# A graph layer in groups of 512 nodes: messages prepared one group further ahead on VectorE and ScalarE, and their low part placed before the bias addition

## The chip, the core and the metric

The kernel runs on one core of a Trainium2 chip. Its time is the device time of one execution in microseconds (us); the time before is the median of 3 runs.

The core has five engines that run side by side, each with a queue of its own in program order, and they wait for each other through semaphores: TensorE (PE in the profile; PEld is its loading of weights), VectorE (DVE), ScalarE (ACT), GpSimd (POOL), and SyncE (SP), which here only starts transfers. Groups of nodes pass through all of them like through a pipeline.

## What is computed

There are 50,000 nodes with 128 features each (x) and 25,000 edges sorted by their target node. Each edge makes a message from its source node and its own features, messages are summed by target, and each node goes through a small network, a residual addition and a layer norm:

```python
msg = jax.nn.relu(node_feat[src] + edge_attr)
agg = jax.ops.segment_sum(msg, dst, num_segments=node_feat.shape[0])
h = node_feat + agg
h = jax.nn.relu(h @ W1 + b1) @ W2 + b2
h = jax.nn.relu(h)
out = _layernorm(x + h)
```

W1 is 128 x 256 and W2 is 256 x 128, all in fp32.

## The kernel before

The nodes are cut into 98 groups of 512 (4 tiles of 128; the last group has 3 tiles of 112). The edges of a group lie in three windows of 128 edges, whose start is found at run time. A selection matrix (sel, one where an edge's target is a node of the group) turns the sum by target into matmuls on TensorE. So that these matmuls can run in a fast format of 32 bits (fp32r) and keep precision, each message is split into a high part (msg_hi, rounded) and a low part (msg_lo, the rest).

The way of one group g:

1. SyncE loads the edge features of the windows into `pre_msg` (`load_ea`, L483) and the nodes into `x_sb` (`load_x`, L478); GpSimd gathers the source rows into `x_src` (`start_gather`, L108), three indirect transfers for a group.
2. VectorE builds sel (`select`, L547) and adds the gathered rows to the edge features (`add_edge_attr`, L559, with its wait for the gather).
3. ScalarE makes msg_hi = relu(pre_msg) (`high_part`, L714).
4. VectorE makes msg_lo = relu(pre_msg) - msg_hi (`low_part`, L571).
5. TensorE turns x (`turn_x`, L812) and adds the messages on top of it in the same PSUM bank (`sum_messages`, L834); ScalarE copies this to `hT` (`copy_hT`, L724).
6. TensorE multiplies with W1 in two halves (`hidden_sum`, L859), ScalarE applies bias and relu to each (`hidden`, L730), TensorE multiplies with W2 (`output_sum`, L867).
7. VectorE adds the bias (`add_bias`, L589), applies relu and adds x (`add_x`, L601), and computes statistics (L608, L617), reciprocal and shift (L623, L628); ScalarE takes the square root (L735) and normalizes (`normalize`, L749); SyncE stores.

The order on each engine is written out by hand. In one turn g of the main loop:

- TensorE: `hidden_sum(g)`, `turn_x(g+1)`, `sum_messages(g+1)`, `output_sum(g)`. `sum_messages` waits for `msg_lo_ready` before its first matmul.
- VectorE: `add_bias(g)`, `low_part(g+2)`, `add_x(g)`, `reciprocal(g-2)`, statistics, `shifts(g-2)`, `select(g+3)`, `aggregate(g)`, `add_edge_attr(g+3)`. `add_bias(g)` waits for `h2_summed`, which the last matmul of `output_sum(g)` sets.
- ScalarE: `hidden(g)` twice, `deviation(g-2)`, `copy_hT(g+1)`, four tiles of `normalize(g-3)` with `high_part(g+2)` between the second and the third.
- GpSimd: the gathers of group g wait for `copy_hT(g - GATHER_AHEAD)`.
- SyncE: `load_x(g+5)`, `load_ea(g+EA_AHEAD)`, `store(g-4)`. `load_ea` of a group that reuses a buffer waits for the low part of the group that had it (EB buffers go round).

Of the kernel before, what the change touches and what calls it, by code (L numbers as in the profile page):

```python
# [35 lines left out]
FAR = float(1 << 20)  # L36


EB, XB, ZB, YB, SB = 6, 6, 6, 4, 4
X_FIRST, X_AHEAD = 2, 5  # L40
GATHER_AHEAD = 3
ACT_TILES = 1
EA_FIRST, EA_AHEAD = 2, 5

FIRST_CHUNKS = 5
SECOND = {1: (0, P0[1]), 2: (0, 128), 3: (0, 128), 4: (P0[2], 128)}
# [5 lines left out]
def partitions(g, c):  # L52
    return LP if g == c["LAST"] else 128


def tiles(g, c):
    return LT if g == c["LAST"] else T


def windows(g, c):  # L60
    return LK if g == c["LAST"] else K


def parts(g, c):

    return PARTS.get(g, [slice(0, windows(g, c))])
# [12 lines left out]
def loads_to(slot, g, first, c):  # L79

    return 16 * sum(len(NEXT) if i == 1 else windows(i, c) for i in range(slot, g + 1, EB) if i >= first)
# [333 lines left out]
def main_path(nc, x, pairs, edge_attr, out, c, sb, sem, checks):  # L415
# [57 lines left out]
    def inside(g):  # L473

        return 0 <= g < GROUPS
# [42 lines left out]
    def main_gpsimd(pool):  # L518
# [8 lines left out]
        for g in range(4, GROUPS):  # L527
            back = g - GATHER_AHEAD
            if inside(back):
# [16 lines left out]
    def main_vector(dve):  # L546
        def select(g):  # L547

            in_range, width = (c["node_in_last"], LT * LW) if g == LAST else (node_in_range, T * WP)
            n = windows(g, c)  # L550
            nc.vector.tensor_tensor(sel[:, g % EB, 0:n, 0:width], in_range[:, :, :].to_broadcast([128, n, width]),  # L551
                                    dst_of[:, g:g + 1, 0:n].rearrange("p a k -> p k a").to_broadcast([128, n, width]),
                                    ALU.is_equal).then_inc(sel_ready, 1)

        def edge_attr_there(g):

            dve.wait_ge(ea_loaded[g % EB], loads_to(g % EB, g, 0, c))

        def add_edge_attr(g, i=0):  # L559

            ks = parts(g, c)[i]
            if g < 4:
                edge_attr_there(g)
            if g < 4:
                dve.wait_ge(c["first_loaded"][2 * g + i], 16 * (ks.stop - ks.start))
            else:
                dve.wait_ge(xsrc_loaded[g % EB], loads_to(g % EB, g, 4, c))
            nc.vector.tensor_tensor(pre_msg[:, g % EB, ks, :], pre_msg[:, g % EB, ks, :], x_src[:, g % EB, ks, :],  # L568
                                    ALU.add).then_inc(sum_ready, 1)

        def low_part(g, i=0):  # L571

            ks = parts(g, c)[i]
            dve.wait_ge(msg_hi_ready, halves_to(g, c) + i + 1)
            nc.vector.scalar_tensor_tensor(msg_lo[:, g % EB, ks, :], pre_msg[:, g % EB, ks, :], 0.0,  # L575
                                           msg_hi[:, g % EB, ks, :].bitcast(FP32), ALU.max, ALU.subtract).then_inc(msg_lo_ready, 1)
# [8 lines left out]
        def add_bias(g):  # L585

            p, n = partitions(g, c), tiles(g, c)
            dve.wait_ge(h2_summed, g + 1)
            nc.vector.tensor_tensor(h2[0:p, g % 2, 0:n, :], h2_ps[g % 2][0:p, 0:n, :], b2_sb[0:p, :, :].to_broadcast([p, n, D]),  # L589
                                    ALU.add).then_inc(h2_ready, 1)  # L590
# [17 lines left out]
                last = nc.vector.bn_stats(stats[0:p, g % SB, t, :], z[0:p, g % ZB, t, :])  # L608
            last.then_inc(stats_ready, 1)

        def aggregate(g):
            p = partitions(g, c)
            dve.wait_ge(stats_ready, g + 1)
            for t in range(tiles(g, c)):
                if t == 1 and g >= 1 and inside(g + 3):
                    edge_attr_there(g + 3)
                last = nc.vector.bn_aggr(mean_var[0:p, g % SB, t, :], stats[0:p, g % SB, t, :])  # L617
            last.then_inc(var_ready, 1)

# [47 lines left out]
        add_x(1)  # L667
        statistics(1)
        select(4)
        aggregate(1)  # L670
        add_edge_attr(4)
        for g in range(2, LAST):
            add_bias(g)
            if inside(g + 2):
                low_part(g + 2)
            add_x(g)
            if inside(g - 2):
                reciprocal(g - 2)
            if g == LAST - 1:
                reciprocal(LAST - 2)  # L680
            statistics(g)
            if inside(g - 2):
                shifts(g - 2)
            if g == LAST - 1:
                shifts(LAST - 2)
            z_free(g + 1)
            if inside(g + 3):
                select(g + 3)
            aggregate(g)
            if inside(g + 3):  # L690
                add_edge_attr(g + 3)
            if g == CHECKED + 1:
                checks["set_general"](dve)
        add_bias(LAST)
# [13 lines left out]
    def main_scalar(act):  # L708
        def source_nodes(k):

            act.wait_ge(c["src_T_ready"], ORDER.index(k) + 1)
            nc.scalar.activation(src_of[:, :, k], src_ps[k], ACT.Copy).then_inc(c["src_of_ready"], 1)

        def high_part(g, i=0):  # L714

            ks = parts(g, c)[i]
            act.wait_ge(sum_ready, parts_to(g, c) + i + 1)
            nc.scalar.activation(msg_hi[:, g % EB, ks, :], pre_msg[:, g % EB, ks, :], ACT.Relu).then_inc(msg_hi_ready, 1)  # L718

        def copy_hT(g):  # L720

            p, n = partitions(g, c), tiles(g, c)
            act.wait_ge(hT_summed, g + 1)
            nc.scalar.activation(hT[:, 0:n, 0:p], sum_bank(g)[:, 0:n, 0:p], ACT.Copy).then_inc(hT_copied, 1)  # L724

        def hidden(g, h):

            p, n = partitions(g, c), tiles(g, c)
            act.wait_ge(h1_summed, g * HC + h + 1)
            nc.scalar.activation(h1T[:, h, 0:n, 0:p], h1T_ps[h][:, 0:n, 0:p], ACT.Relu, bias=b1_sb[:, h:h + 1]).then_inc(h1_ready, 1)  # L730

        def deviation(g):
            p, n = partitions(g, c), tiles(g, c)
            act.wait_ge(var_ready, g + 1)
            nc.scalar.activation(std[0:p, g % SB, 0:n], mean_var[0:p, g % SB, 0:n, 1], ACT.Sqrt, bias=eps_col[0:p, :]).then_inc(std_ready, 1)  # L735

        def y_free(g):

            if g >= YB:
                act.wait_ge(out_stored[g % YB], (g // YB) * 16)  # L740

        def normalize(g, t):

            p = partitions(g, c)
            if t == 0:
                act.wait_ge(shift_ready, g + 1)
            elif t == T - 1 and g < LAST - 3:
                y_free(g + 1)
            return nc.scalar.activation(y[0:p, g % YB, t, :], z[0:p, g % ZB, t, :], ACT.Identity,  # L749
                                        bias=shift[0:p, g % SB, t:t + 1], scale=rstd[0:p, g % SB, t:t + 1])  # L750

        high_part(0, 0)
        high_part(0, 1)
        act.wait_ge(c["starts_summed"], 1)
        nc.scalar.activation(c["starts_row"][:, :, 0:K].rearrange("a g k -> a k g"),
                             c["prep_ps"][0][0:1, 0:K * GROUPS].rearrange("a (k g) -> a k g", k=K),
                             ACT.Copy).then_inc(c["starts_row_ready"], 1)
        copy_hT(0)
        source_nodes(ORDER[0])
        hidden(0, 0)  # L760
        high_part(1)
        source_nodes(ORDER[1])
        hidden(0, 1)
        source_nodes(ORDER[2])
        copy_hT(1)
        hidden(1, 0)
        high_part(2, 0)
        hidden(1, 1)
        copy_hT(2)
        hidden(2, 0)  # L770
        high_part(3, 0)
        hidden(2, 1)
        deviation(0)
        copy_hT(3)
        high_part(4)
        for g in range(3, LAST):
            for h in range(HC):
                hidden(g, h)
            if inside(g - 2):
                deviation(g - 2)  # L780
            if inside(g + 1):
                copy_hT(g + 1)
            for t in range(T):
                if inside(g - 3):
                    last = normalize(g - 3, t)
                if t == 1 and inside(g + 2):
                    high_part(g + 2)
            if inside(g - 3):
                last.then_inc(y_ready, 1)
        deviation(LAST - 2)  # L790
        for h in range(HC):
            hidden(LAST, h)
        for t in range(T):
            if t == 3:
                deviation(LAST - 1)
            last = normalize(LAST - 3, t)
        last.then_inc(y_ready, 1)
        y_free(LAST - 1)
        normalize(LAST - 1, 0).then_inc(last_y_act_ready, 1)
        deviation(LAST)  # L800
        y_free(LAST)
        normalize(LAST, 0).then_inc(last_y_act_ready, 1)
# [490 lines left out]
```

## Time and profile before

| what | value |
|---|---|
| time, median of 3 runs (lowest, highest) | 476.75 us (476.61, 477.19) |
| span of the profiled execution, first to last instruction | 508.3 us |
| the profiled execution's own time beyond its span | not given |
| TensorE busy in the span | 469.2 us (92%) |
| VectorE busy | 409.9 us (81%) |
| ScalarE busy | 399.9 us (79%) |
| GpSimd busy | 320.8 us (63%) |
| moved by DMA | 90.89 MB, mean 179 GB/s |
| share of the chain that ended last, by engine | PE 87%, issue 5%, ACT 3%, DVE 2% |

The profiled execution is one run with the profiler's records switched on; the timed runs are others. Busy time counts instructions at work. An entry in square brackets behind an instruction of the timeline is the idle time of its engine just before it, and what ended it by the semaphores; "issue" stands for idle time that the profile puts down to nothing, "remote" or "another core or an unknown queue" for a release whose sender it did not find. Ends of matmuls are modelled, starts are recorded.

### The profile page before, as it was taken

Reading aid. Unit: us, or ns where it says so; the run is one execution under the profiler, and the core shown is the slowest. Engines: PE = TensorE matmul, PEld = TensorE weight load, DVE = VectorE, ACT = ScalarE, POOL = GpSimd, SP = SyncE. Lnnn points to the kernel's source line nnn. Section 1 sums busy time; section 2 is a strip of 40 time slices with the busy share of each in tenths; the row PEclk is TensorE's granted clock in tenths of the full one; section 3 lists DMA queues with packets and bytes.
Section 4 is the critical chain, followed back from the end, with each engine's and each line's share of the span. In section 5 each row is a group of like instructions: output and inputs, shape, how many; then the busy total and the mean of one; then the engine's idle time right before and its main releaser. Section 6 shows DMA issues by size and latency. Waiting matters only on the chain.

```text
span 508.3 us, 9923 instructions
## 1 busy us (share of the span) xinstructions
PE 469.2 (92%) x2959; PEld 360.2 (71%) x2959; DVE 409.9 (81%) x1539; ACT 399.9 (79%) x881; POOL 320.8 (63%) x315
## 2 busy tenths in 40 slices
PE   5879999999989999989998989989899989989994
PEld 3647777676776777767786767767677867767773
DVE  6567879788797887977887877878778878878885
ACT  2328988797888898877887877878778878878885
POOL 7566766666756676666766656656566666666713
PEclk9979999999999999999999999999999999999999
DMA  5644656655656566655666656657556666656613
GB/s 134 168 135 155 193 185 201 196 175 184 195 173 190 183 206 203 177 174 177 195 199 181 192 173 184 186 172 204 170 183 186 202 182 182 203 173 188 218 58 117
DMA packets 81930, 90.89 MB, mean 179 GB/s; under 512 B 13841, under 2 KB 52372, under 8 KB 81876
## 3 DMA queue, kind: packets, MB, share of 16 engines
q1 hardware_dynamic: 71874, 70.80, 43.3%
q0 software_dynamic: 9728, 19.46, 16.6%
q8 instruction: 23, 0.38, 0.3%
q14 instruction: 31, 0.25, 0.1%
q10 hardware_dynamic: 274, 0.00, 0.0%
HBM read 64.61 MB, written 25.60 MB: 177 GB/s over the span
## 4 chain that ended last, share of the span: by engine, by line
PE 87%; issue 5%; ACT 3%; DVE 2%; another core or an unknown queue 2%; DMA 1%; POOL 0%; SPq 0%; DVEq 0%
PE h_ps L867 33%; PE h1T_ps L859 32%; PE hT_ps L834 13%; PE hT_ps L812 8%; ACT h1T L730 1%; ACT y L749 1%; ACT hT L724 1%; DMA dst_next<-in_dst_dram 1%; ACT msg_hi L718 0%; DVE stats L608 0%; DVE z L601 0%; DVE h L589 0%; DVE before_in_row L288 0%; DVE row_holds L358 0%
## 5 line engine op out<-in xcount | busy, mean ns | idle before, releaser
L109 POOL DMA_INDIRECT x_src<-in_x_dram,src_of x287 | 306.5, 1068 | 165.7 <-ACT hT L724 91.6
L867 PE MATMUL h_ps<-w_sb,h1T 128*128 128x128 f32 x1564 | 195.3, 278 | 3.2 <-ACT h1T L730 3.1
L867 PEld LDWEIGHTS h_ps<-w_sb,h1T 128*128 128x128 f32 x1564 | 183.7, 193 | 5.0 <-ACT h1T L730 4.9
L859 PE MATMUL h1T_ps<-hT,w_sb 128*128 128x512 f32 x392 | 185.7, 596 | 1.6 <-ACT hT L724 1.1
L730 ACT ACTIVATE h1T<-h1T_ps,b_sb 128x512 f32<-128x512 f32 x196 | 128.8, 680 | 55.6 <-PE h1T_ps L859 30.8
L749 ACT ACTIVATE y<-z,shift,rstd 128x128 f32<-128x128 f32 x382 | 165.6, 481 | 1.4 <-DVE shift L628 1.3
L589 DVE TENSOR_TENSOR h<-h_ps,b_sb 128x512 f32<-128x512 f32 x98 | 67.4, 688 | 81.9 <-remote 37.6
L859 PEld LDWEIGHTS h1T_ps<-hT,w_sb 128*128 128x128 f32 x392 | 67.5, 192 | 49.3 <-issue 47.7
L834 PE MATMUL hT_ps<-sel,msg_hi 128*128 128x168 f32 (+1 forms) x281 | 72.9, 293 | 20.8 <-issue 20.8
L608 DVE BATCH_NORM_STATS2 stats<-z 128x6 f32<-128x128 f32 x391 | 85.3, 281 | 0.0
L812 PEld LDWEIGHTS hT_ps<-ident,x_sb 128*128 128x128 f32 (+1 forms) x375 | 46.9, 141 | 50.0 <-issue 49.6
L724 ACT ACTIVATE hT<-hT_ps 128x512 f32<-128x512 f32 (+1 forms) x95 | 56.5, 595 | 21.5 <-PE hT_ps L834 17.5
L834 PEld LDWEIGHTS hT_ps<-sel,msg_hi 128*128 128x128 f32 x281 | 53.7, 191 | 26.3 <-issue 26.3
L834 PE MATMUL hT_ps<-sel,msg_lo 128*128 128x168 f32 (+1 forms) x281 | 67.4, 275 | 0.0
L601 DVE SCALAR_TENSOR_TENSOR z<-h,x_sb 128x512 f32<-128x512 f32 x98 | 66.8, 682 | 0.1
L551 DVE TENSOR_TENSOR sel<-node_in_range,dst_of 128x528 fp32r<-128x528 f32 x95 | 66.6, 701 | 0.0
L718 ACT ACTIVATE msg_hi<-pre_msg 128x384 fp32r<-128x384 f32 (+1 forms) x99 | 50.9, 514 | 17.5 <-issue 14.0
L575 DVE SCALAR_TENSOR_TENSOR msg_lo<-pre_msg,msg_hi 128x384 fp32r<-128x384 f32 (+1 forms) x99 | 54.0, 546 | 3.3 <-ACT msg_hi L718 2.2
L812 PE MATMUL hT_ps<-ident,x_sb 128*128 128x128 f32 (+1 forms) x375 | 56.3, 272 | 0.0
L568 DVE TENSOR_TENSOR pre_msg<-pre_msg,x_src 128x384 f32<-128x384 f32 (+2 forms) x101 | 51.7, 512 | 4.6 <-issue 2.9
L834 PEld LDWEIGHTS hT_ps<-sel,msg_lo 128*128 128x128 f32 x281 | 53.9, 192 | 0.0
L617 DVE BATCH_NORM_AGGREGATE mean_var<-stats 128x2 f32<-128x6 f32 x391 | 36.4, 155 | 0.1
(115 smaller groups left out, 121.2 us busy)
## 6 DMA issues: line engine op xcount, KB each, us to landing
x_sb<-in_x_dram SPq DMA_DIRECT2D x97, 256.0 KB
out_dram<-y SPq DMA_DIRECT2D x97, 256.0 KB
pre_msg<-in_edge_attr_dram SPq DMA_DIRECT2D x292, 64.0 KB
x_src<-in_x_dram,src_of POOLq DMA_INDIRECT x287
w_sb<-in_w_dram SPq DMA_DIRECT2D x2, 128.0 KB
x_sb<-in_x_dram SPq DMA_DIRECT2D x1, 168.0 KB
out_dram<-y SPq DMA_DIRECT2D x1, 168.0 KB
dst_rows<-in_dst_dram SPq DMA_DIRECT2D x1, 97.7 KB
```

The lines of the kernel that those rows point to most:

```text
L109: nc.gpsimd.indirect_dma_start(out=c["x_src"][:, g % EB, k, :], out_offset=None, in_=x, in_offset=bass.IndirectOffsetOnAxis(ap=c["src_of"] ...
L551: nc.vector.tensor_tensor(sel[:, g % EB, 0:n, 0:width], in_range[:, :, :].to_broadcast([128, n, width]), dst_of[:, g:g + 1, 0:n].rearrange ...
L589: nc.vector.tensor_tensor(h2[0:p, g % 2, 0:n, :], h2_ps[g % 2][0:p, 0:n, :], b2_sb[0:p, :, :].to_broadcast([p, n, D]), ALU.add).then_inc(h ...
L601: nc.vector.scalar_tensor_tensor(z[0:p, g % ZB, 0:n, :], h2[0:p, g % 2, 0:n, :], 0.0, x_sb[0:p, g % XB, 0:n, :], ALU.max, ALU.add).then_in ...
L608: last = nc.vector.bn_stats(stats[0:p, g % SB, t, :], z[0:p, g % ZB, t, :])
L724: nc.scalar.activation(hT[:, 0:n, 0:p], sum_bank(g)[:, 0:n, 0:p], ACT.Copy).then_inc(hT_copied, 1)
L730: nc.scalar.activation(h1T[:, h, 0:n, 0:p], h1T_ps[h][:, 0:n, 0:p], ACT.Relu, bias=b1_sb[:, h:h + 1]).then_inc(h1_ready, 1)
L749: return nc.scalar.activation(y[0:p, g % YB, t, :], z[0:p, g % ZB, t, :], ACT.Identity, bias=shift[0:p, g % SB, t:t + 1], scale=rstd[0:p, ...
L812: nc.tensor.matmul(sum_bank(g)[:, t, 0:p], x_sb[0:p, g % XB, t, :], ident[0:p, 0:p], is_transpose=True, start=(t == 0), stop=False, skip_g ...
L834: last = nc.tensor.matmul(sum_bank(g)[:, 0:n, p0:p1], part[:, g % EB, k, :], cols, start=False, stop=final, skip_group_check=True)
L859: nc.tensor.matmul(h1T_ps[h][:, 0:n, 0:p], w1_sb[:, h * 128:(h + 1) * 128], hT[:, 0:n, 0:p], start=True, stop=True).then_inc(h1_summed, 1)
L867: last = nc.tensor.matmul(h2_ps[g % 2][0:p, t, :], h1T[:, h, t, 0:p], w2_sb[:, h, :], start=(h == 0 and t == 0), stop=(h == HC - 1), skip_ ...
```

## The change

VectorE and ScalarE prepare messages one group further ahead, from group 11 on. To hold them, the edge buffers (`pre_msg`, `x_src`, `sel`, `msg_hi`, `msg_lo` and their semaphores) go from 6 to 8, gathers wait for the copy of hT four groups back and no longer three, and edge features are loaded six groups ahead and no longer five.

On VectorE, up to turn 7 the loop selects and adds for g+3 as before; turn 7 does it for g+4 too, as an addition at its end; from turn 8 on it is g+4. From turn 9 on `low_part(g+2)` comes ahead of `add_bias(g)` and no longer behind it. On ScalarE, turn 8 makes two high parts (groups 10 and 11), and from then on turn g makes that of g+3. TensorE's program is the same.

```diff
-EB, XB, ZB, YB, SB = 6, 6, 6, 4, 4
+EB, XB, ZB, YB, SB = 8, 6, 6, 4, 4
 X_FIRST, X_AHEAD = 2, 5
-GATHER_AHEAD = 3
+GATHER_AHEAD = 4
 ACT_TILES = 1
-EA_FIRST, EA_AHEAD = 2, 5
+EA_FIRST, EA_AHEAD = 2, 6
+
+FURTHER = 7
...
-        def aggregate(g):
+        def aggregate(g, ahead=None):
...
-                if t == 1 and g >= 1 and inside(g + 3):
-                    edge_attr_there(g + 3)
+                if t == 1 and ahead is not None and inside(ahead):
+                    edge_attr_there(ahead)
...
-        aggregate(1)
+        aggregate(1, 4)
         add_edge_attr(4)
         for g in range(2, LAST):
+            ahead = g + (4 if g > FURTHER else 3)
+            low_first = g > FURTHER + 1
+            if low_first and inside(g + 2):
+                low_part(g + 2)
             add_bias(g)
-            if inside(g + 2):
+            if not low_first:
                 low_part(g + 2)
             add_x(g)
...
-            if inside(g + 3):
-                select(g + 3)
-            aggregate(g)
-            if inside(g + 3):
-                add_edge_attr(g + 3)
+            if inside(ahead):
+                select(ahead)
+            aggregate(g, ahead)
+            if inside(ahead):
+                add_edge_attr(ahead)
+            if g == FURTHER:
+                select(g + 4)
+                edge_attr_there(g + 4)
+                add_edge_attr(g + 4)
...
                 if inside(g - 3):
                     last = normalize(g - 3, t)
-                if t == 1 and inside(g + 2):
+                if g == FURTHER + 1 and t == 0:
                     high_part(g + 2)
+                ahead = g + (3 if g > FURTHER else 2)
+                if t == 1 and inside(ahead):
+                    high_part(ahead)
```

## Rows read from the trace of the kernel before

**Rows 1.** The page: its span, and the granted TensorE clock in 40 slices.

```profile
span 508.3 us, 9923 instructions
...
PEclk9979999999999999999999999999999999999999
```

**Rows 2.** Waits, 41.9 to 498.5: who waited for whom; total us, times, longest.

```profile
DVE h L589 <- remote: 37.1, 14, 2.8
DVE h L589 <- PE h_ps L867: 28.5, 30, 2.6
...
PEld hT_ps L834 <- issue: 26.3, 23, 1.6
...
PEld h_ps L867 <- ACT h1T L730: 0.6, 3, 0.2
```

**Rows 3.** Timeline of an undisturbed turn: start us, length, engine, line, instruction, count.

```profile
119.55 1.88 PE L859 MATMUL h1T_ps<-hT,w_sb 128*128 128x512 f32 x4
119.77 0.68 DVE L589 TENSOR_TENSOR h<-h_ps,b_sb 128x512 f32<-128x512 f32 x1
...
120.44 0.56 DVE L575 SCALAR_TENSOR_TENSOR msg_lo<-pre_msg,msg_hi 128x384 fp32r<-128x384 f32 x1
...
121.08 1.24 ACT L730 ACTIVATE h1T<-h1T_ps,b_sb 128x512 f32<-128x512 f32 x2
...
121.62 0.33 PE L834 MATMUL hT_ps<-sel,msg_hi 128*128 128x176 f32 x1
```

**Rows 4.** Timeline of the disturbed turn before it, from 113.6.

```profile
113.68 1.88 PE L859 MATMUL h1T_ps<-hT,w_sb 128*128 128x512 f32 x4
...
115.78 0.69 DVE L589 TENSOR_TENSOR h<-h_ps,b_sb 128x512 f32<-128x512 f32 x1 [2.44 <-remote]
115.82 1.38 ACT L730 ACTIVATE h1T<-h1T_ps,b_sb 128x512 f32<-128x512 f32 x2 [1.15 <-issue]
116.39 0.55 DVE L575 SCALAR_TENSOR_TENSOR msg_lo<-pre_msg,msg_hi 128x384 fp32r<-128x384 f32 x1
...
116.99 0.19 PEld L834 LDWEIGHTS hT_ps<-sel,msg_hi 128*128 128x128 f32 x1 [1.23 <-issue]
```

**Rows 5.** Timeline of another disturbed turn, from 220.7.

```profile
220.76 1.88 PE L859 MATMUL h1T_ps<-hT,w_sb 128*128 128x512 f32 x4
...
223.28 0.69 DVE L589 TENSOR_TENSOR h<-h_ps,b_sb 128x512 f32<-128x512 f32 x1 [2.76 <-issue]
...
224.49 0.35 PE L834 MATMUL hT_ps<-sel,msg_hi 128*128 128x176 f32 x1 [1.41 <-issue]
224.67 1.26 ACT L730 ACTIVATE h1T<-h1T_ps,b_sb 128x512 f32<-128x512 f32 x2 [2.82 <-remote]
```

**Rows 6.** Windows: six undisturbed turns; length, then busy us of the engines.

```profile
41.92:69.59 27.67, 27.67 (x182) 21.64 (x181) 24.44 (x90) 24.39 (x54) 18.64 (x19) 1.00 0.61 184
```

**Rows 7.** The chain that ended last, at the start: start us, us, what.

```profile
13.41 2.94 PE h1T_ps L859 x4
...
26.12 3.72 another core or an unknown queue
...
31.61 3.38 another core or an unknown queue
...
35.67 3.52 PE h1T_ps L859 x4
```

**Rows 8.** Timeline of the last group, from 497.

```profile
498.50 1.30 PE L859 MATMUL h1T_ps<-hT,w_sb 128*128 128x336 f32 x4
```

**Rows 9.** Groups by line and shape, 41.9 to 498.5: busy us, mean ns | idle.

```profile
L551 DVE TENSOR_TENSOR sel<-node_in_range,dst_of 128x528 fp32r<-128x528 f32 x91 | 63.8, 701 | 0.0
...
L718 ACT ACTIVATE msg_hi<-pre_msg 128x384 fp32r<-128x384 f32 x92 | 48.0, 522 | 10.4 <-issue 7.5 <-DVE pre_msg L568 1.9
L568 DVE TENSOR_TENSOR pre_msg<-pre_msg,x_src 128x384 f32<-128x384 f32 x91 | 47.7, 525 | 0.0
```

## Prediction

> **What bounds the kernel now.** I read the page's head first, then the waits of the long middle part, then the timeline of single turns, then windows over undisturbed turns, and last both ends of the run.
>
> TensorE runs at full clock nearly throughout [rows 1]. Six turns without a disturbance are one solid block of TensorE work: 27.67 us in which PE is busy for 27.67, so a turn costs 27.67 / 6 = 4.612 us, and neither VectorE (24.44 / 6 = 4.07) nor ScalarE (24.39 / 6 = 4.07) fills it [rows 6]. In such a turn nothing but TensorE's own work sets the pace. The message's low part ends at 120.44 + 0.56 = 121.00, and TensorE wants it at 121.62, so it comes 0.62 us early; ScalarE's first half of h1T ends at about 121.08 + 0.62 = 121.70, and TensorE wants it after the six message matmuls, of some 0.11 us each from start to start, so at about 122.3: 0.6 us early as well [rows 3].
>
> But the profiled execution has turns of another kind. In the middle part TensorE's weight loads wait 23 times before the first message matmul, 26.3 us in all, and nearly nowhere else for another engine (0.6 us for h1T) [rows 2]. One of them shows why. TensorE has begun the next W1 product at 113.68, so the W2 product before it is through, but the bias addition that waits for it starts 115.78 - 113.68 = 2.10 us later, against 0.22 in the good turn; behind it stands the low part (116.39), and the message matmul follows at 116.99 [rows 3, 4]. VectorE idled for 2.44 us before, so it was not late itself: the word from TensorE was. ScalarE, which waits for the W1 product that began only at 113.68, is released 0.04 us after VectorE, at 115.82 [rows 4]. Two completions that lie a product apart arrive together: what is held back is TensorE's signalling, not its matmuls.
>
> What this costs is found from both ends. From 41.92 (turn 4) to 498.50 (turn 97) are 93 turns: 456.58 - 93 x 4.612 = 27.7 us lost [rows 6, 8]. From the first W1 product at 13.41 to 41.92 are four turns: 28.51 - 18.45 = 10.1 us lost [rows 6, 7]. What is left is 508.3 - 27.7 - 10.1 = 470.5 us: the run with no loss between its first product and its last group [rows 1].
>
> Now the median, 476.75. It is 31.6 us under the profiled span, and only 476.75 - 470.5 = 6.2 us above the run without losses. So 37.8 us of losses in the profiled execution stand against 6.2 in the timed ones, and the start keeps some: of its 10.1 us, 3.72 and 3.38 are late signals of the same sort, and 3.52 - 1.88 = 1.64 is a product at the low clock [rows 3, 7]; at least 10.1 - 8.7 = 1.4 us is left. The timed runs have therefore between 0 and 6.2 - 1.4 = 4.8 us of stalls in the middle, under a fifth of the trace's 27.7. (If what precedes 13.41 or follows the last product is also shorter unprofiled, there is room for somewhat more.) That is the main reading: the stalls that the change goes at belong largely to the profiled execution.
>
> The Trainium skill (NOTIFIC — the notification-queue block, section 7.1, Overflow: three behaviours, one of which stalls the engine) says that inside the block that writes the profiler's records a full pipeline always holds back its producer rather than lose a record, and that this could throttle an engine. No row here shows that block; the late signals would fit it. The skill (Runtime: NRT & Kernel Launch, The launch sequence) also gives about 6.2 us (by chance the figure found above) by which a profile's total exceeds the reported execution time; that alone would leave 508.3 - 6.2 = 502.1, and the median does not agree.
>
> **The change, part by part.** Low part ahead of the bias addition: nothing is added or removed, 0.55 us changes places. Before, msg_lo(g+2) stood behind a wait for W2's product of turn g; now it waits only for msg_hi(g+2), which ScalarE makes a turn (4.6 us) earlier than before. VectorE fills with it the half microsecond (27.67 - 24.44 = 3.23, / 6 = 0.54) that it has idle [rows 6]. In a turn such as that of [rows 4] TensorE would not stop for the message at all; what is late next is h1T. There ScalarE's first half ends at 115.82 + 0.69 = 116.51, and TensorE, not having waited, would want it at 113.68 + 2.07 + 0.64 = 116.4: nearly the whole 1.23 us comes back. In [rows 5] ScalarE's h1T itself starts at 224.67, 3.91 after the W1 product began, where it should be 1.53; it ends 1.8 us or so too late, so out of 1.9 lost there next to nothing comes back. Between these ends, all and none, I take half: 14 us of the trace's 27.7, and of the timed runs' 0 to 4.8 us half is 0 to 2.4. As the late signals of the start show that few of them need be there, I take 1 us of stalls and 0.5 us of gain.
>
> New wait at the head of VectorE's turn: behind low_part(g+2) now stand the bias addition, add_x, the statistics and, through z, SyncE's load of x and ScalarE's normalization. It costs nothing as long as msg_hi(g+2) is there; it was made in ScalarE's turn g-1, some 4 us earlier. If that cover went, each turn would lose what is missing.
>
> The step ahead, once: VectorE's turn 7 gets one more select and one more addition, 0.70 + 0.53 = 1.23 us [rows 9], less the 0.54 idle, so it enters turn 8 about 0.7 late. There the low part still follows the bias addition, with 0.62 to spare: 0.1 us lost. ScalarE's turn 8 has one more high part, 0.52 [rows 9], which may also wait for the sum that comes 1.23 later; at worst 1.75 - 0.6 = 1.15 us late with h1T, at best nothing, since it too has about 0.55 idle in each turn. I take 0.2, nearer to the idle time seen. It cannot be a gain.
>
> Loads and gathers: SyncE issues a group's edge features one turn earlier and GpSimd its gathers one copy of hT earlier; VectorE's addition, which uses both, moves one turn earlier too, so the distance is the same. There are two more buffers, so the wait for a buffer's old content is no nearer. At the start SyncE issues one more group of edge features ahead of x's group 5, which is wanted only in turn 4; GpSimd's gathers from group 4 on are let go a turn sooner, at a time when the start waits for data. I count -0.3 to +0.3 us, and take 0. The last groups do select and addition one turn earlier, which leaves the tail, from 498.50 on, untouched.
>
> Sum: against the profiled span, 508.3 - 14 + 0.2 = about 494.5. Against the median, 476.75 - 0.5 + 0.2 = 476.4. The sum cannot be carried over from the span to the median as it is, because the term that it rests on is mostly not there.
>
> **The rivals.** A measurement of this kernel can tell about 0.2%, 0.95 us, from no change.
>
> (a) The forecast: few stalls in the timed runs, 476.4, own range 475.8 to 477.7. For it: the 6.2 us; two completions released together; the exact 4.612 of each good turn, with every engine 0.5 us or more ahead. 0.54.
>
> (b) The stalls are real and only rarer without the profiler, at the upper end of what fits (2 to 5 us), and more than half comes back, or the start hides less loss than I think: 2.4 us or so at half, 4.8 at all, so 474.4, down to 472. The Trainium skill (Perfetto Trace Analysis, Optimization Strategy) would have it so: find what a gap on the busiest engine waits for and make that start sooner. Read to the letter it would give 476.75 x 494.5 / 508.3 = 463.8, under the 470.5 of a run without any loss, so it cannot hold in full. 0.36.
>
> (c) Slower: the step ahead in turns 7 and 8 costs its upper bound. ScalarE falls behind by 1.75 us there, h1T of turn 9 comes 1.15 us late for TensorE, and as ScalarE has only 0.55 a turn to catch up, a second turn may lose some tenths: 476.75 + 1.2 = 477.95. It decides from the point at which ScalarE's lag passes 0.6 + 0.95 us. Against it: the sum for group 11 is not wanted on TensorE before turn 10. 0.10.
>
> That the change does not do what it says can be left out: the order on VectorE is the program's.
>
> **How the numbers follow.** Likeliest (a), 476.4. Faster by over 0.2% is (b), 0.36; same (a), 0.54; slower (c), 0.10. For 8 in 10 I leave out the lowest tenth, under 473.2 (nearly all of the 4.8 us back, and a little more), and reach up to 477.9.
>
> **What would show it.** In the trace after: the idle time before the first message matmul falls from 26.3 us [rows 2] to under 3; TensorE's wait for h1T (0.6 us) grows to some 10 to 15; the span is about 494 though the median hardly moves; the bias addition still has its late starts; good turns still take 4.61 us; from turn 9 on the low part ends before the bias addition begins. In turns 8 to 10 a wait of TensorE of over 1 us would be (c). I am wrong if the median falls by as much as the span does, or if the span keeps its 26.3 us.

## The result, and the profile after

| | time, us (lowest to highest) | ratio to the kernel before, 95% interval |
|---|---|---|
| before, 11 runs | 476.32 (475.46 to 477.19) | |
| after, 11 runs | 477.61 (476.85 to 479.75) | 1.0035 (1.002 to 1.005) |
| after, a second set of 12 runs | 478.45 (476.50 to 482.84) | 1.0064 (1.0038 to 1.0091) |

The change makes the kernel slower, by 0.35% and then by 0.64%. The forecast was 476.4 us and no change beyond 0.2%. The first time, 477.61, lies inside the range that was given (473.2 to 477.9), the second, 478.45, above it, and both move the way that was given the least chance. The profiled execution of after has a time of its own of 476.99 us, 2.2 us beyond its span.

The page of after, its span and the granted clock (they answer to [rows 1]):

```profile
span 474.8 us, 9925 instructions
...
PEclk9999999999999999999999999999999999999999
```

Waits of after from 34 to 462 us (they answer to [rows 2]; who waited for whom: us in total, times, longest):

```profile
DVE h L591 <- PE h_ps L880: 35.5, 87, 1.5
...
ACT msg_hi L728 <- DVE pre_msg L570: 2.7, 4, 1.6
DVE pre_msg L570 <- DMA x_src<-in_x_dram,src_of: 1.8, 2, 1.3
PEld hT_ps L847 <- DVE msg_lo L577: 1.2, 1, 1.2
```

The late signals are gone: none of VectorE's waits for TensorE is released by "remote" any more, and where 23 weight loads waited for the first message, one does. (That the change did not remove them is seen below, where the kernel before is profiled again.) That one wait is new, and so is the line above it in the list: VectorE's addition waits for a gather.

A good turn of after (timeline: start us, length, engine, line; it answers to [rows 3]), and six of them as a window, columns as in [rows 6]:

```profile
119.15 1.88 PE L872 MATMUL h1T_ps<-hT,w_sb 128*128 128x512 f32 x4
...
121.22 0.33 PE L847 MATMUL hT_ps<-sel,msg_hi 128*128 128x176 f32 x1
...
123.01 0.55 DVE L577 SCALAR_TENSOR_TENSOR msg_lo<-pre_msg,msg_hi 128x384 fp32r<-128x384 f32 x1
...
123.76 1.02 PE L872 MATMUL h1T_ps<-hT,w_sb 128*128 128x512 f32 x2
...
123.96 0.69 DVE L591 TENSOR_TENSOR h<-h_ps,b_sb 128x512 f32<-128x512 f32 x1 [0.41 <-PE h_ps L880]
```

```profile
105.40:133.10 27.70, 27.70 (x182) 21.67 (x181) 25.16 (x90) 24.64 (x56) 18.26 (x19) 1.00 0.70 200
```

The order is as written: the low part ends at 123.56, the bias addition starts at 123.96. It is wanted at 121.22 + 4.61 = 125.83, so it comes 2.3 us early instead of 0.6 [rows 3]. The turn is still 123.76 - 119.15 = 4.61 us, and TensorE fills it.

From turn 4 on all full turns of after take that, but for turn 30 (0.29 us longer, in every kernel here) and turn 9 (6.00 us, from 57.80 to 63.80). Timeline around turn 9, with the engine's idle time before an instruction in brackets:

```profile
56.94 0.53 DVE L570 TENSOR_TENSOR pre_msg<-pre_msg,x_src 128x384 f32<-128x384 f32 x1
...
57.38 0.70 DVE L553 TENSOR_TENSOR sel<-node_in_range,dst_of 128x528 fp32r<-128x528 f32 x1
...
57.80 1.88 PE L872 MATMUL h1T_ps<-hT,w_sb 128*128 128x512 f32 x4
...
59.40 0.56 DVE L570 TENSOR_TENSOR pre_msg<-pre_msg,x_src 128x384 f32<-128x384 f32 x1 [1.32 <-DMA x_src<-in_x_dram,src_of]
...
59.88 0.68 DVE L591 TENSOR_TENSOR h<-h_ps,b_sb 128x512 f32<-128x512 f32 x1
59.99 0.52 ACT L728 ACTIVATE msg_hi<-pre_msg 128x384 fp32r<-128x384 f32 x1 [1.58 <-DVE pre_msg L570]
...
60.48 0.57 DVE L577 SCALAR_TENSOR_TENSOR msg_lo<-pre_msg,msg_hi 128x384 fp32r<-128x384 f32 x1
...
61.10 0.35 PE L847 MATMUL hT_ps<-sel,msg_hi 128*128 128x176 f32 x1 [0.98 <-DVE msg_lo L577]
61.19 1.24 ACT L740 ACTIVATE h1T<-h1T_ps,b_sb 128x512 f32<-128x512 f32 x2
...
61.91 2.05 PE L880 MATMUL h_ps<-w_sb,h1T 128*128 128x128 f32 x16
...
63.80 1.45 PE L872 MATMUL h1T_ps<-hT,w_sb 128*128 128x512 f32 x3
```

VectorE's turn 7 does its usual addition (56.94), the extra select (57.38), and then holds for 1.32 us in front of the extra addition, that of group 11, until its source rows land. Behind it stand the bias addition of turn 8 and the low part of group 10, in the old order, and TensorE wants that low part: 61.10 - 57.80 = 3.30 us after its W1 product began instead of 121.22 - 119.15 = 2.07, so 1.23 lost there and 0.16 more before 63.80. ScalarE carries the wait too: its extra high part waits 1.58 us for the same addition, and the first half of h1T ends at about 61.19 + 0.62 = 61.81. In the good turn the W2 product begins 2.80 us after W1's, here that would be 60.60. So by this estimate ScalarE alone would have cost about the same 1.2 us, had the low part been in time.

The chain of waits from 50 to 66 us consists, up to the extra addition, of GpSimd's gathers one behind the other and of the landing of the last (a line of the chain: start us, us, what):

```profile
56.26 3.04 DMA x_src<-in_x_dram,src_of
```

And GpSimd's timeline shows why it is late. The three gathers of group 11, the first of 12, and further on the last of 19 and the first of 20:

```profile
53.24 0.95 POOL L111 DMA_INDIRECT x_src<-in_x_dram,src_of  x1 [0.30 <-issue]
54.49 1.46 POOL L111 DMA_INDIRECT x_src<-in_x_dram,src_of  x1 [0.30 <-issue]
56.26 1.29 POOL L111 DMA_INDIRECT x_src<-in_x_dram,src_of  x1 [0.30 <-issue]
57.85 1.05 POOL L111 DMA_INDIRECT x_src<-in_x_dram,src_of  x1 [0.30 <-issue]
...
89.07 0.94 POOL L111 DMA_INDIRECT x_src<-in_x_dram,src_of  x1 [0.30 <-issue]
90.72 0.95 POOL L111 DMA_INDIRECT x_src<-in_x_dram,src_of  x1 [0.71 <-ACT hT L734]
```

Up to group 19 GpSimd issues back to back, 0.30 us between two gathers, and never waits for a copy of hT. From the first gather of group 4 (24.49) to that of group 20 (90.72, less 0.41 of wait) are 16 groups: 65.8 / 16 = 4.11 us for a group, against a turn of 4.61. It is behind from the start and gains half a microsecond a turn. The change lets it start a copy of hT earlier, but it wasn't waiting for a copy of hT.

### The profile page after: what moved, and what is told of

It reads as the page before. It is cut to its first block, busy times and chain, and to the rows that moved or that the text cites. A ratio compares the mean times of both kernels' runs of the same rounds, so it can differ in the third digit from the quotient of the medians.

```text
span 474.8 us, 9925 instructions
## 1 busy us (share of the span) xinstructions
PE 459.3 (97%) x2959; PEld 358.0 (75%) x2959; DVE 419.7 (88%) x1539; ACT 401.2 (84%) x881; POOL 307.2 (65%) x315
## 4 chain that ended last, share of the span: by engine, by line
PE 86%; POOL 7%; DMA 2%; issue 2%; DVE 2%; ACT 0%; ACTq 0%; DVEq 0%
PE h_ps L880 34%; PE h1T_ps L872 32%; PE hT_ps L847 12%; PE hT_ps L825 8%; POOL x_src L111 6%; DMA x_src<-in_x_dram,first_pairs 1%; DMA x_src<-in_x_dram,src_of 1%; DMA first_pairs<-in_pairs_dram 1%; DVE h L591 0%; DVE stats L610 0%; PE hT_ps L854 0%; DVE z L603 0%; POOL x_src L126 0%; DVE pre_msg L570 0%; DVE mean_var L619 0%
## 5 line engine op out<-in xcount | busy, mean ns | idle before, releaser
L111 POOL DMA_INDIRECT x_src<-in_x_dram,src_of x287 | 292.9, 1021 | 140.9 <-ACT hT L734 75.3
L740 ACT ACTIVATE h1T<-h1T_ps,b_sb 128x512 f32<-128x512 f32 x196 | 133.8, 685 | 31.3 <-PE h1T_ps L872 20.1
L603 DVE SCALAR_TENSOR_TENSOR z<-h,x_sb 128x512 f32<-128x512 f32 x98 | 68.5, 699 | 3.0
```

What stands on the lines that cost most here:

```text
L111: nc.gpsimd.indirect_dma_start(out=c["x_src"][:, g % EB, k, :], out_offset=None, in_=x, in_offset=bass.IndirectOffsetOnAxis(ap=c["src_of"] ...
L603: nc.vector.scalar_tensor_tensor(z[0:p, g % ZB, 0:n, :], h2[0:p, g % 2, 0:n, :], 0.0, x_sb[0:p, g % XB, 0:n, :], ALU.max, ALU.add).then_in ...
```

## The experiments

The first theory (A) is that the loss is this wait: VectorE asks for a gather a turn earlier before GpSimd is a turn ahead. The rivals are the extra 1.23 us of work on VectorE (B) and the eight buffers with their earlier loads (C).

**The kernel before, profiled once more.** No edit.

> The kernel before, unchanged, profiled once more. Theory A (the 27.7 us of late signals in the first trace belong to that one execution): a span near 474 us, no idle time before the first message matmul in the middle, every turn 4.61 us. Rival (they come with every profile of this kernel, because its low part stands behind the bias addition): a span near 508 us again with some 23 waits.

Its span and waits from 34 to 460:

```profile
span 473.7 us, 9923 instructions
```

```profile
DVE h L589 <- PE h_ps L867: 46.5, 91, 0.9
...
ACT msg_hi L718 <- DVE pre_msg L568: 0.5, 1, 0.5
```

Time 475.46 us. No turn of the middle is longer but turn 30 (0.29); the first four turns lose 2.6 us. The 27.7 us of stalls of [rows 2, 4, 5] belong to that one execution; none of the later traces has them, and why that one had them stays open. Against this trace, the last group of after begins 1.2 us later (465.02 against 463.83): 1.38 more in the middle and 0.08 in the first four turns, less 0.28 because its first product came earlier. VectorE's additions of groups 10 and 11 here, then the first and the last gather of group 11 and the first of 13:

```profile
57.13 0.53 DVE L568 TENSOR_TENSOR pre_msg<-pre_msg,x_src 128x384 f32<-128x384 f32 x1
61.81 0.53 DVE L568 TENSOR_TENSOR pre_msg<-pre_msg,x_src 128x384 f32<-128x384 f32 x1
```

```profile
53.74 0.94 POOL L109 DMA_INDIRECT x_src<-in_x_dram,src_of  x1 [0.30 <-issue]
...
56.46 1.28 POOL L109 DMA_INDIRECT x_src<-in_x_dram,src_of  x1 [0.30 <-issue]
...
61.85 1.30 POOL L109 DMA_INDIRECT x_src<-in_x_dram,src_of  x1 [0.37 <-ACT hT L724]
```

From the last gather's issue to the addition are 61.81 - 56.46 = 5.35 us. In after the addition could have begun at 57.38 + 0.70 = 58.08, so 58.08 - 56.26 = 1.82 us are left, and the gather takes 3.04.

The first trace of before, on which the prediction rests, hides this. There GpSimd works back to back only up to group 5, and from group 6 on it waits for a copy of hT before each of the next groups (timeline; the last gather of group 5 and the first of 6), at group 11 for 0.85 us:

```profile
32.42 0.94 POOL L109 DMA_INDIRECT x_src<-in_x_dram,src_of  x1 [0.30 <-issue]
35.88 0.94 POOL L109 DMA_INDIRECT x_src<-in_x_dram,src_of  x1 [2.52 <-ACT hT L724]
```

That execution lost 10.1 us in its first four turns, this one 2.6. The time that TensorE lost at the start was a lead for GpSimd, so the disturbed trace not only shows stalls that are not there otherwise, it also leaves out GpSimd's backlog.

**The step ahead at another turn, and never.** One number each (in after 7); the last never makes the step and keeps the eight buffers and the earlier loads and gathers (it also has a guard, so that `low_part` isn't called beyond the last group):

```diff
-FURTHER = 7
+FURTHER = 4      # f4;  10: f10;  24: f24;  1000: bufs_only
```

> FURTHER = 4: the step ahead three turns earlier than in the changed kernel, when GpSimd is further behind. Theory A (wait for the gather, 0.45 us more for each turn earlier): a wait of 1.3 + 1.4 = 2.7 us on VectorE and 2.5 to 3 us lost on TensorE in turn 6; 2 to 3 us slower than the kernel before. Rival B (the extra work): 1.2 to 1.4 us lost as with 7.

> The changed kernel with FURTHER = 10 instead of 7: the step ahead is made three turns later, nothing else. Theory A (the 1.4 us lost in turn 9 are a wait for the gather of the extra group: GpSimd is still behind and gains only about 0.45 us on TensorE in each turn): the wait of 1.3 us shrinks by 3 x 0.45 to nothing, and the time comes to within 0.3 us of the kernel before. Rival B (the 1.23 us of extra work on VectorE do it): still 1.2 to 1.4 us lost, now in turn 12. Rival C (more buffers or the other start cost the time): still 1.3 us slower, with no stalled turn.

> FURTHER = 24: the step ahead is made when GpSimd has long caught up. Theory A: no wait for the gather; VectorE's extra 1.23 us alone cost TensorE 0 to 0.2 us; time as the kernel before, within 0.2%. Rival B: 1.2 to 1.4 us lost in turn 26. Rival C: 1.3 us slower with no stalled turn.

> The eight buffers, the gathers four groups back and the edge features six ahead, but the step ahead and the low part's new place are never made (FURTHER beyond the last group). Theory A and rival B: as the kernel before, within 0.2%. Rival C: 1.3 us slower.

| step in turn | time, us | ratio, 95% interval | VectorE's waits for a gather in the trace | loss behind the step |
|---|---|---|---|---|
| 4 | 480.18 | 1.0086 (1.0063 to 1.0109) | 2.57 at the step | turn 6: 4.10 |
| 7 | 477.61 | 1.0035 (1.002 to 1.005) | 1.32 at the step, 0.5 later | turn 9: 1.39 |
| 10 | 476.83 | 1.0011 (0.9999 to 1.0023) | 0.22 at the step, 1.46 three groups later, 1.1 before the step | turns 12, 15: 0.50 |
| 24 | 476.20 | 1.0003 (0.999 to 1.0015) | none | none |
| never | 476.02 | 1.0001 (0.9992 to 1.001) | none | none |

With the step in turn 24 the select, the addition and the high part are all still done, and nothing is lost: B falls. Without the step nothing is lost either: C falls. (One execution of f24 out of eleven, at 478.57 us with a mean granted clock of 0.988, stands apart; it was not profiled.) Turn 10 missed what A expected of it: the wait at the step has shrunk to 0.22 us but isn't gone, and the time is 0.6 us above before instead of within 0.3. Three groups after the step the addition of group 17 waits again, the longest of the four waits from 34 to 460 (line of the waits):

```profile
DVE pre_msg L570 <- DMA x_src<-in_x_dram,src_of: 2.8, 4, 1.5
```

It begins at 86.47 and could have begun 1.46 us earlier, at 85.01; the last gather of its group was issued at 81.56, 3.45 us before that. GpSimd isn't a full turn ahead by then, and this gather took 4.9 us. In f4 the wait is as A said, but the loss is more than the wait, and the time 4.3 us above before instead of 2 to 3 (DVE and PE timeline, then a window with the columns of [rows 6]):

```profile
46.80 0.56 DVE L570 TENSOR_TENSOR pre_msg<-pre_msg,x_src 128x384 f32<-128x384 f32 x1 [2.57 <-DMA x_src<-in_x_dram,src_of]
...
48.50 0.35 PE L847 MATMUL hT_ps<-sel,msg_hi 128*128 128x176 f32 x1 [2.23 <-DVE msg_lo L577]
```

```profile
49.60:53.00 3.40, 3.40 (x17) 3.39 (x17) 2.33 (x11) 2.96 (x8) 2.49 (x3) 0.50 0.60 183
```

After TensorE had stood still for 2.23 us, its granted clock was at 0.50, the lower level of 1.2 GHz, for 3.4 us from 49.60 on. Half of that time, 1.7 us, is lost beside the wait.

**The wait taken away where it stood.** The extra addition of turn 7 reads the gathered rows of group 10, and the rows of group 11 are waited for three turns of VectorE later.

```diff
             if g == FURTHER:
                 select(g + 4)
                 edge_attr_there(g + 4)
-                add_edge_attr(g + 4)
+                nc.vector.tensor_tensor(pre_msg[:, (g + 4) % EB, :, :], pre_msg[:, (g + 4) % EB, :, :],
+                                        x_src[:, (g + 3) % EB, :, :], ALU.add).then_inc(sum_ready, 1)
+            if g == FURTHER + 3:
+                dve.wait_ge(xsrc_loaded[(FURTHER + 4) % EB], loads_to((FURTHER + 4) % EB, FURTHER + 4, 4, c))
```

> The changed kernel, FURTHER = 7, whose extra addition of turn 7 reads the gathered rows of group 10, which are there, in place of those of group 11 (the messages of group 11 are then not the reference's); its gather still runs, and is waited for three turns later. All of the extra work stays and only the wait for the gather goes. Theory A (the wait of 1.3 us is what TensorE loses): at most 0.2 us lost in turn 9; the time within 0.2% of the kernel before, some 1.2 us under the changed kernel. Rival B (the extra work of 1.23 us): still 1.2 to 1.4 us lost in turn 9.

481.04 us, ratio 1.0117 (1.0084 to 1.015): A's time was missed. Turn 9 lost only 0.09 us, the price of the extra work, as A said. But the next addition, that of group 12, met the same queue (timeline):

```profile
61.42 1.28 POOL L111 DMA_INDIRECT x_src<-in_x_dram,src_of  x1 [0.30 <-issue]
...
65.46 0.62 DVE L570 TENSOR_TENSOR pre_msg<-pre_msg,x_src 128x384 f32<-128x384 f32 x1 [3.29 <-DMA x_src<-in_x_dram,src_of]
...
66.60 0.35 PE L850 MATMUL hT_ps<-sel,msg_hi 128*128 128x176 f32 x1 [1.81 <-DVE msg_lo L577]
```

Turn 10 lost 2.84 us. The wait is no property of one gather; whoever asks a turn early pays until GpSimd is a turn ahead. The last of the three gathers of this group was issued at 61.42. The addition could have begun at 65.46 - 3.29 = 62.17, only 0.75 us later, and the rows were there 65.46 - 61.42 = 4.0 us later, where 3.04 did in after. So it stayed open whether late gathers were chance, however early they are issued (D), or backlog (A). The profiled execution, at 478.47 us, is the fastest of the six; the four slowest (480.14 to 483.96 us) have mean granted clocks of 0.986 to 0.992, and what they lost beyond these 2.9 us isn't shown.

**GpSimd given a lead.** Third windows of groups 4 to 8 aren't gathered, five gathers fewer; VectorE's additions keep their size.

```diff
+FEWER = range(4, 9)
...
             for k in range(windows(g, c)):
-                start_gather(nc, x, g, k, xsrc_loaded[g % EB], c)
+                if not (g in FEWER and k == 2):
+                    start_gather(nc, x, g, k, xsrc_loaded[g % EB], c)
```

> The changed kernel, but GpSimd issues no gather for the third window of groups 4 to 8 (five gathers fewer; the step ahead stays in turn 7). Left out: the source rows of those five windows; VectorE's addition of these groups keeps its size and adds the first window's rows to all three. Five gathers less, at about 1.39 us each (4.16 us for the three of a group), put GpSimd about 6.9 us further ahead from group 9 on, while the extra group asks for its gather one turn of 4.61 us earlier. Theory A (GpSimd's backlog): the lead covers the turn, so VectorE waits for no gather at the extra addition (1.32 us in the change) or in the five turns after it, those turns lose 0.1 us or nothing, and the time is within 0.2% of before. Rival D (single gathers land late by chance, however early they are issued): waits of 1 to 3 us for a gather remain at one of turns 7 to 12, and the time stays 0.3 to 0.6% above before, as with the change.

476.00 us, ratio 1.0002 (0.9991 to 1.0013), the step still in turn 7. The only kind of wait that VectorE has from 34 to 110, the end of its turn 7 with the beginning of turn 8, and the first and the last gather of group 11:

```profile
DVE h L599 <- PE h_ps L888: 5.4, 13, 0.5
```

```profile
57.43 0.52 DVE L578 TENSOR_TENSOR pre_msg<-pre_msg,x_src 128x384 f32<-128x384 f32 x1
57.87 0.70 DVE L560 TENSOR_TENSOR sel<-node_in_range,dst_of 128x528 fp32r<-128x528 f32 x1
58.49 0.55 DVE L578 TENSOR_TENSOR pre_msg<-pre_msg,x_src 128x384 f32<-128x384 f32 x1
58.96 0.68 DVE L599 TENSOR_TENSOR h<-h_ps,b_sb 128x512 f32<-128x512 f32 x1
```

```profile
48.31 1.26 POOL L117 DMA_INDIRECT x_src<-in_x_dram,src_of  x1 [0.88 <-ACT hT L742]
...
51.12 0.95 POOL L117 DMA_INDIRECT x_src<-in_x_dram,src_of  x1 [0.30 <-issue]
```

GpSimd now waits for hT at group 11, so it has caught up; the last gather is issued 5.1 us earlier than in after (51.12 against 56.26) and 58.49 - 51.12 = 7.4 us ahead of its addition. There is no wait for a gather, no turn loses anything but turn 30, and the loss is gone. A holds: with the lead the same step costs nothing, and D's waits don't appear. Landings vary by themselves all the same: in this trace, from 34 to 460, a gather lands 2.5 to 5.1 us after its issue, 3.3 in the median, and in f10 2.5 to 4.9. So D is right that single gathers come late, and wrong that issuing them earlier doesn't help: 7.4 us cover the latest of them. The backlog leaves an addition too little time, and how a landing happens to fall decides which addition waits and for how long. The five transfers also leave the queues a little emptier, but in after they were issued 14 us and more before the extra addition.

**The low part first, without the further step** (an edit of the kernel before):

```diff
+            low_first = g > 8
+            if low_first and inside(g + 2):
+                low_part(g + 2)
             add_bias(g)
-            if inside(g + 2):
+            if not low_first:
                 low_part(g + 2)
```

> The kernel before with the low part ahead of the bias addition from turn 9 on, and nothing made further ahead. The high part that it waits for is then made in the same turn, and ends about 0.3 us after TensorE begins its next W1 product; the bias addition behind it starts at 0.9 instead of 0.2 us. VectorE has 0.54 us idle in a turn. Theory A (a wait at the head of VectorE's queue holds all that stands behind it): VectorE becomes the bound with 4.7 to 4.9 us a turn, 8 to 25 us slower. Rival (ScalarE makes room, for the high part comes 0.5 us earlier once VectorE's addition does): within 0.2%.

490.93 us, ratio 1.0308 (1.0293 to 1.0324). ScalarE's high part and VectorE's low part in one turn, from 197:

```profile
197.17 0.52 ACT L721 ACTIVATE msg_hi<-pre_msg 128x384 fp32r<-128x384 f32 x1 [0.47 <-DVE pre_msg L568]
...
197.73 0.56 DVE L575 SCALAR_TENSOR_TENSOR msg_lo<-pre_msg,msg_hi 128x384 fp32r<-128x384 f32 x1 [0.59 <-ACT msg_hi L721]
```

VectorE's addition, ScalarE's high part and VectorE's low part now form a ring through two engines, and from turn 17 on nearly every turn takes 0.19 us longer, as A said (4.80 us a turn, 15 us in all). This is the wait at the head of VectorE's turn without the cover; the step ahead is what keeps it free.

**A late signal made on purpose.** In eight turns VectorE, once it has the W2 product's signal, does 1.9 us of scratch work ahead of the bias addition: in the kernel before, and in f24, where the low part comes ahead of it.

```diff
+        def hold(g):
+            dve.wait_ge(h2_summed, g + 1)
+            for i in range(3):
+                nc.vector.scalar_tensor_tensor(held[:, i, :], c["node_in_group"][:, :], 0.0,
+                                               c["node_in_group"][:, :], ALU.max, ALU.add)
...
+            if 24 < g < LAST - 4 and g % 8 == 0:
+                hold(g)
             add_bias(g)
```

> The kernel before with a late signal put in: in 8 turns (32, 40, ..., 88) VectorE, once the W2 product has come, does three additions on a scratch tile, some 1.9 us, ahead of the bias addition. Theory A (the low part behind the bias addition is what a late bias addition stops TensorE with; it has 0.62 us to spare): 8 x (1.9 - 0.6) = 10 us slower.

> The changed kernel with FURTHER = 24 and the same scratch additions in the same 8 turns, between the low part and the bias addition. Theory A (the low part no longer hangs on the bias addition; VectorE takes up 0.54 us a turn): 0 to 3 us slower than the kernel before. Rival (the time lost is VectorE's throughput, not the order): 10 us slower, as without the change.

The kernel before: 485.41 us, ratio 1.0188 (1.0169 to 1.0208), and 1.20 to 1.23 us for each held turn. With the order of after: 478.56 us, 1.0057 (1.0038 to 1.0077), 0.37 us each. Waits from 150 on, of the one and of the other:

```profile
PEld hT_ps L844 <- DVE msg_lo L576: 9.5, 8, 1.2
```

```profile
ACT y L769 <- DVE shift L638: 5.8, 7, 0.8
...
PEld h_ps L890 <- ACT h1T L750: 2.3, 8, 0.3
```

The message is no longer late; what is late next is VectorE's shift, behind it ScalarE's normalization, and behind that h1T. The protection is real, 0.83 of 1.2 us, against a delay of VectorE alone. In [rows 4, 5] ScalarE was released late too, and what the new order gives back in such a turn isn't shown. The quiet executions have nothing for it to protect from.

**The changed kernel once more.** No edit.

> The changed kernel once more, beside the run without the wait on the same chip. Both theories: some 1.3 us slower than the kernel before, with 1.2 to 1.5 us lost in turn 9, ended by the low part of group 10.

478.45 us, ratio 1.0064; the loss of 1.2 to 1.5 us in turn 9 that both theories expected isn't there. In its trace the step itself waits for nothing (turn 9 loses 0.09) and the gathers of the next two groups are late instead, by 0.53 and 1.07 us; turn 11 loses 0.68, and the first four turns lose 3.7 instead of 2.7. So which group pays, and how much, differs between executions. Behind the step this execution loses 0.77 us in all; the rest of what it is longer than the second trace of before (476.1 against 473.7) stands ahead of turn 4, which begins at 36.58 us here, and anywhere from 34.71 to 35.98 in the other traces of the changed program, those as fast as before among them. Three of the first eleven runs of after, at 479.4 to 479.8 us, have a mean granted clock of 0.990 to 0.992, like f4's 0.991, and of the timed runs of the kernel before whose clock is on record none is under 0.994. That a half-clock stretch follows a longer wait there too is likely, but no such run was profiled, and the mean alone doesn't say where such a stretch lies: in this trace, with 0.993, one lies at the start, from 11.7 to 15.1.

## Why the prediction was wrong, point by point

- **The stalls belong to the profiled execution: right, and shown.** The run without losses, 470.5, plus 2.6 at the start (the prediction had at least 1.4) and 0.3 in turn 30 gives 473.4, and the second trace of before has 473.7. One term was missing: of the 6.2 us between 470.5 and the median some 2 lie outside the span (476.99 - 474.8 = 2.2 in after), so the middle had room for hardly any stall, not for up to 4.8. The Trainium skill (Runtime: NRT & Kernel Launch, the section on the launch sequence) has the profile's total above the reported time, by some 6 us; no run here shows that total, and the reported time is above the span.
- **The low part's gain of 0.5 us: nothing was there to gain.** The mechanism (a late signal no longer holds the message, and h1T is late next) is right: 1.2 against 0.37 us in the held turns. Its number of stalls was the error, and the held turns imitate a late signal on VectorE's side only. Rival (b), which rested on them, falls with it.
- **The wait at the head of VectorE's turn costs nothing under its cover: right.** Without the cover it is 0.19 us a turn.
- **The extra work of the step, 0.2 us: right in size.** It is 0.09 where no gather is late at the step, and nothing in turn 24 or with GpSimd ahead.
- **"VectorE's addition ... moves one turn earlier too, so the distance is the same": this step failed.** I moved both ends of the distance by one turn on paper, the release of a gather and its use. But a gather starts when it is released and when GpSimd is through with the one before. With GpSimd back to back the second decides until about group 20, so the use moved by a turn, the start by 0.2 us (from the first product, 53.24 - 13.63 = 39.61 against 53.74 - 13.91 = 39.83), and the distance went from 5.35 to 1.82 us. I gave it 0, at most +0.3 us; at the profiled step it was 1.3. The prediction shows no row of GpSimd. In the trace that it rests on they would have misled: with the lead that GpSimd had there from group 6 on, the release decides, and by these rows the sentence would have held in that execution (not tried). It takes the second trace to see that it fails. The Trainium skill (DMA: Bandwidth & Descriptors, Anatomy of one DMA — SWDGE (gpsimd) path) fits such a transfer as some 2.0 us plus its bytes at 436 GB/s, an estimate of 2.15 us for the 64 KB of a gather. The trace decides: it has 3.04, and either is more than the 1.82 that was left.
- **Rival (c): the right turn and nearly the right price (1.2 against 1.39 us), the wrong cause.** ScalarE is behind in turn 8 as it says, yet through its wait for the addition, not through its own work; without the gather's wait the same work costs 0.1. Its chance of 0.10 was for the cause that I named, and the one at work had none.
- **What would show it:** good turns still take 4.61 us, the low part comes first, the wait of 26.3 us is under 3 (1.2), all as said. A TensorE wait for h1T of 10 to 15 us, late starts of the bias addition and a span near 494 weren't seen, as the execution that was profiled had no late signals. The one wait of about 1 us that turns 8 to 10 show was named as the sign of a loss, and is.

## What to carry to other kernels

When a use is moved ahead, look up in the trace what starts the thing used: if its queue works back to back, moving its release moves nothing, and the distance shrinks by all that the use has moved. A once-only step ahead is cheapest after the slowest producer has gained that lead; here its place was worth between 0 and 0.9%. And profile the kernel before a second time before counting the stalls of one trace as something to gain, or the lead of an engine in it as something to rely on.

## What the runs showed of the hardware

- One profiled execution can hold stalls that no other has: the span was 508.3 us once and 473.7 the next time, for the same program; its cause stays open.
- Indirect gathers of 64 KB issued one after another took GpSimd 1.24 to 1.77 us each from start to start (after, up to group 19; 4.11 us for three, on average). In the run with GpSimd's lead they landed 2.5 to 5.1 us after the issue, 3.3 in the median.
- A single stop of TensorE of 2.23 us was followed, about a microsecond after it resumed, by 3.4 us at half the granted clock (f4); stops of 0.98 us (after) and 1.81 us (the wait taken away) were not.
